# Transformer block on one core: a new order of the attention work in every slot, with half of the transposing products placed singly

## The diff under test

The table `UNITS` and the list `WORK` are replaced by `SLOTS`, one string for each slot in which every piece of work has a word: `S0` and `S1` are the two halves of the scores, each `m` the next part of the product with v, `s10`, `bc4` and so on the units. A product with v of a split pair now has six parts of one 512-column product each; for the other pairs the first and the fourth `m` are the two products and the rest nothing. A unit that is repeated (`qt0 m qt0 m`) is made of parts: each word is one of the four products of a `kt` or `qt`, or one of the two of `xT` and `zT`. `stats`, `rstd`, `norm` and `recip` are words as well, so that these four are placed like the rest. Other engines treat a unit at its last word. The last step, from slot 2 on, and the feed-forward part keep their order.

```diff
-UNITS = [
-    [("s", 4), ("s", 5), ("s", 6), ("s", 7), ("xT", 0), ("qt", 4), ("mT", 1)],
...
+SLOTS = [
+    "S0 s4 s5 m s6 m s7 xT0 xT0 m m S1 m qt4 qt4 m mT1 qt4 qt4",
+    "S0 m s8 S1 m qkv02 qt5 qt5 qt5 qt5 qkv12 m m m m",
...
-STATISTICS_AT, NORMALISE_AT, RECIPROCALS_AT = 4, 6, (5, 2)
-WORK = [("un",), ("scores", 0), ("scores", 1), ("pv", 0), ("pv", 1), ("pv", 2), ("pv", 3)]
...
+def slot_parts(st, s):
+
+    if st.tail and s > 1:
+        parts = [("part", u, part, part == PARTS[u[0]] - 1) for _, u in units(st, s) for part in range(PARTS[u[0]])]
+        return [("recip", 1)] * (s == TAIL_RECIPROCALS_AT) + parts
+    held = {"scores": st.attn, "pv": st.attn if s >= 1 else st.out, "un": st.attn if s >= 2 else st.out,
+            "stats": st.norm, "rstd": st.norm, "norm": st.norm}
+    return [w for w in ORDER[s]
+            if (not st.tail and has(st, w[1]) if w[0] == "part" else not st.tail and (st.attn, st.out)[w[1]] if w[0] == "recip"
+                else held[w[0]])]
+
 def slot_order(st, s):
...
+    return [(PLACE[w[1]], w[1]) if w[0] == "part" else (None, w)
+            for w in slot_parts(st, s) if w[0] != "part" or w[3]]
...
-                    for h in range(2):
-                        for ch in range(C):
-                            ins = pe.matmul(ps[:, h * N + ch * P:h * N + (ch + 1) * P],
-                                            qk_rot[:, ch, first + h, :, :].rearrange("p t d -> p (t d)"),
-                                            ident_r[:, :], start=True, stop=True)
+                    h, ch = part // 2, part % 2
+                    ins = pe.matmul(ps[:, part * P:(part + 1) * P],
+                                    qk_rot[:, ch, first + h, :, :].rearrange("p t d -> p (t d)"),
+                                    ident_r[:, :], start=True, stop=True)
...
-                if part >= 2:
+                if part >= 4:
                     before, batch = SPLIT_PAIRS.index(pair), 0 if s >= 1 else -1
-                    pe.wait_ge(pool_lo_ready, st.count(C * len(SPLIT_PAIRS), C * before + part - 1, batch))
+                    pe.wait_ge(pool_lo_ready, st.count(C * len(SPLIT_PAIRS), C * before + part - 3, batch))
```

More of the change, by code:

```diff
@@ L48, with parsed @@
 EPS = 1e-5
-UNITS = [
[8 rows of a table removed]
-]
-ALL_UNITS = [(slot, u) for slot, units in enumerate(UNITS) for u in units]
+SLOTS = [
[8 rows of a table added]
+]
+def parsed(slots):
+    every, n, found = " ".join(slots).split(), 0, []
+    for text in slots:
+        slot, product = [("un",)], 0
+        for word in text.split():
+            kind = word.rstrip("0123456789")
+            number = word[len(kind):]
+            if kind == "S":
+                slot.append(("scores", int(number)))
+            elif kind == "m":
+                slot.append(("pv", product))
+                product += 1
+            elif kind in ("stats", "rstd", "norm", "recip"):
+                slot.append((kind, int(number or 0)))
+            else:
+                name = (kind, *map(int, number)) if kind == "qkv" else (kind, int(number))
+                slot.append(("part", name, every[:n].count(word), word not in every[n + 1:]))
+            n += 1
+        found.append(slot)
+    return found
+ORDER = parsed(SLOTS)
+ALL_UNITS = [(slot, w[1]) for slot, order in enumerate(ORDER) for w in order if w[0] == "part" and w[3]]
+PARTS = {w[1][0]: w[2] + 1 for order in ORDER for w in order if w[0] == "part" and w[3]}
+PLACE = {u: k for k, (_, u) in enumerate(ALL_UNITS)}
 LATE_UNITS = ([("qt", s) for s in range(4, PAIRS)] + [("s", h) for h in range(4, HEADS)] + [("mT", q) for q in range(1, 4)]
@@ L803, in step @@
                 for s in range(TAIL_SLOTS if st.tail else PAIRS):
[L804 to L807, removed]
-                    if st.norm and s == NORMALISE_AT:
-                        normalise_tokens(st.count(1, 1, 2), 0 if st.number == B - 2 else st.batch(2))
-                    if st.out and s == (TAIL_RECIPROCALS_AT if st.tail else RECIPROCALS_AT[1]):
-                        reciprocals(st, 1, -1)
-                    if st.attn and s == RECIPROCALS_AT[0]:
-                        reciprocals(st, 0, 0)
                     for place, w in slot_order(st, s):
@@ L861, in wait_for_reader, with unit @@
                     pe.wait_ge(x2_ready, st.count(1, 1, of))
-            def unit(st, place, u):
+            def unit(st, place, u, part, last):
                 kind, ps, par = u[0], (tail_ps if st.tail else unit_ps)[bank(st, place)], st.par(ahead(u))
@@ L928, in unit @@
                 if kind == "zT":
-                    pe.wait_ge(z_ready, st.count(1, 1, -1))
-                    for ch in range(C):
-                        ins = pe.transpose(ps[:, ch * P:(ch + 1) * P], z_sb[:, ch * P:(ch + 1) * P], ident[:, :])
-                ins.then_inc(unit_full, 1)
+                    if part == 0:
+                        pe.wait_ge(z_ready, st.count(1, 1, -1))
+                    ins = pe.transpose(ps[:, part * P:(part + 1) * P], z_sb[:, part * P:(part + 1) * P], ident[:, :])
+                if last:
+                    ins.then_inc(unit_full, 1)
             def scores(st, s, jc):
@@ L958, in product_with_v @@
                 if pair not in SPLIT_PAIRS:
[L959 to L960 removed]
+                    if part in (0, 3):
+                        jc = part // 3
                         ins = pe.matmul(o_ps[i][0:DH + 1, :], v_whole[par][:, jc, g, :],
```

57 lines of the change are left out of this document (27 added, 30 removed), and 13 rows, old and new, of tables (SLOTS, UNITS).

## The computation

```
h = layernorm(x) * (1 + ca) + sa
q, k, v = h @ Wq, h @ Wkv          # 16 query heads, 4 key and value heads, 64 wide
q, k = rotary(q), rotary(k)
attn = softmax(q @ k.T * 64**-0.5)
x = x + ga * ((attn @ v) @ Wo + bo)
h = layernorm(x) * (1 + cb) + sb
x = x + gb * (gelu(h @ binarized(w1).T + b1) @ binarized(w2).T + b2)
```

## The kernel as it stood

| | |
|---|---|
| median of 3 runs | 736.14 us |
| the profiled execution | 736.22 us, of which its span 734.4 us |
| mean granted clock of PE | 0.983 |
| busy: PE, DVE, ACT, POOL | 93%, 72%, 75%, 59% |
| the chain that ended last | PE 52%, issue 17%, DVE 16%, POOL 9%, ACT 4% |
| DVE's waits for the DMA of the sums | 57.6 us in all, 16 times |

### One profiled run, no edit

How to read it: one execution, slowest core, us unless ns; L and a number is a source line. 1 busy time by engine, 2 the same in 40 slices (tenths; PEclk the granted TensorE clock), 3 DMA queues, 4 the chain that set the end, 5 groups by cost and what they waited for, 6 DMA issues and landing times.

```text
span 734.4 us, 13498 instructions
## 1 busy us (share of the span) xinstructions
PE 680.9 (93%) x3733; PEld 520.1 (71%) x3733; DVE 530.4 (72%) x1195; ACT 552.7 (75%) x1148; POOL 430.8 (59%) x397
## 2 busy tenths in 40 slices
PE   3489999999999999999999999999999999998897
PEld 3366676776767677777777776767776777776786
DVE  5766777778777777777777877777777777847763
ACT  2569777777787778777777778777877877767686
POOL 0548574857667565757484766756575748643110
PEclk9789999999999999999999999999999999998999
DMA  8021101111101111110111111111111011110111
GB/s 233 11 44 29 33 18 31 32 32 30 30 16 30 30 30 30 30 29 17 29 30 30 30 30 23 23 30 30 30 30 30 17 37 26 31 33 2 36 30 51
DMA packets 31580, 24.75 MB, mean 34 GB/s; under 512 B 16688, under 2 KB 26944, under 8 KB 31552
## 3 DMA queue, kind: packets, MB, share of 16 engines
q1 hardware_dynamic: 31552, 24.40, 15.7%
HBM read 4.47 MB, written 2.10 MB: 9 GB/s over the span
## 4 chain that ended last, share of the span: by engine, by line
PE 52%; issue 17%; DVE 16%; POOL 9%; ACT 4%; DMA 1%; DVEq 1%; SPq 0%; ACTq 0%; POOLq 0%
PE unit_ps L926 8%; PE o_ps L972 7%; DVE o_t L733 5%; PE o_ps L961 4%; PE score_ps L944 4%; PE score_ps L946 4%; PE unit_ps L910 4%; PE unit_ps L899 4%; PE o_ps L1027 4%; POOL probs_lo L485 4%; POOL rot_sum L471 3%; PE unit_ps L883 2%; DVE rot_b L720 2%; PE unit_ps L884 2%; PE unit_ps L885 2%
## 5 line engine op out<-in xcount | busy, mean ns | idle before, releaser
L485 POOL TENSOR_TENSOR probs_lo<-probs,probs_hi 128x512 fp32r<-128x512 f32 x160 | 202.4, 1282 | 51.4 <-ACT probs_hi L621 51.4
L471 POOL TENSOR_TENSOR rot_sum<-rot_a,rot_b 128x512 f32<-128x512 f32 (+1 forms) x96 | 106.2, 1106 | 161.4 <-DVE rot_b L720 161.1
L728 DVE TENSOR_REDUCE w_all<-unit_ps 128x2 f32<-128x512 f32 x256 | 166.4, 684 | 13.9 <-PE unit_ps L910 12.8
L618 ACT ACTIVATE probs<-score_ps 128x512 f32<-128x512 f32 x256 | 147.3, 589 | 4.2 <-PE score_ps L946 0.8
L910 PEld LDWEIGHTS unit_ps<-k_hi,q_hilo 128*128 128x128 f32 x512 | 92.2, 191 | 51.0 <-issue 14.3
L475 POOL TENSOR_TENSOR qk_rot<-rot_sum,qk_rot 128x512 fp32r<-128x512 f32 (+1 forms) x96 | 105.3, 1103 | 26.7 <-ACT qk_rot L570 26.7
L910 PE MATMUL unit_ps<-k_hi,q_hilo 128*128 128x256 f32 x512 | 112.2, 303 | 5.3 <-DVE o_t L733 4.4
L899 PEld LDWEIGHTS unit_ps<-ident_r,qk_rot 128*128 128x128 f32 x640 | 93.2, 193 | 30.8 <-issue 16.1
L733 DVE TENSOR_TENSOR o_t<-o_un,unit_ps 64x256 f32<-64x256 f32 x248 | 103.6, 418 | 13.8 <-PE unit_ps L920 9.6
L944 PE MATMUL score_ps<-q_hilo,k_hi 128*128 128x512 f32 x256 | 108.8, 425 | 1.5 <-DMA q_him<-neg_max_t 1.5
L899 PE MATMUL unit_ps<-ident_r,qk_rot 128*128 128x128 f32 x640 | 101.4, 285 | 1.7 <-POOL qk_rot L475 1.5
(11 more groups left out here) (119 smaller groups left out, 1129.7 us busy)
## 6 DMA issues: line engine op xcount, KB each, us to landing
q_him<-q_hilo SPq DMA_DIRECT2D x64, 256.0 KB
out_x<-w_all SPq DMA_DIRECT2D x16, 128.0 KB, 1.8
xa<-in_L_attn_x SPq DMA_DIRECT2D x3, 640.0 KB, 8.2
q_him<-neg_max_t SPq DMA_DIRECT2D x64, 4.0 KB
w_all<-in_L_attn_Wq SPq DMA_DIRECT2D x1, 512.0 KB, 4.5
w_sb<-in_L_ffn_w SPq DMA_DIRECT2D x2, 256.0 KB, 3.0
wo_sb<-in_L_attn_Wo SPq DMA_DIRECT2D x1, 512.0 KB, 7.1
sums<-o_un SPq DMA_DIRECT2D x32, 8.0 KB, 2.0
```

The lines of the kernel that those rows point to most:

```text
L471: pool.tensor_tensor(total, rot_a[k % 2][:, 0:heads, :], rot_b[k % 2][:, 0:heads, :], ALU.add).then_inc(rot_summed, 1)
L485: pool.tensor_tensor(probs_lo[s % 2][:, jc, :, :], probs[s % 2][:, jc, :, :], probs_hi[s % 2][:, jc, :, :].bitcast(F32), ALU.subtract).the ...
L618: ins = act.activation(probs[s % 2][:, jc, :, :].rearrange("p h i -> p (h i)"), score_ps[jc][:, :], ACT.Exp, scale=SCALE)
L728: dve.tensor_reduce(neg_max[u[1] // 4][:, first:first + C], ps[:, :].rearrange("p (c j) -> p c j", c=C), AX.X, ALU.max, negate=True).then_ ...
```

## Forecast, written ahead of the run

PE was taken as the bound, with 2.25 us of waits in each 39.64 us step. Winning 2.1 us in fourteen steps (29.4) plus 1 for steps 0 and 15 took 736.2 to 706 us, range 699 to 722.

## On the chip

Change in run time: -3.2%.

The changed kernel takes 712.69 us (median of 4 runs, 712.14 to 713.32) against 736.19 us of the kernel before (median of 4 runs beside it); the ratio is 0.9682, 95% interval 0.9665 to 0.9699. That is 23.5 us faster. The forecast was 706, with a range of 699 to 722: right in direction and inside the range, but 30.4 us of gain were forecast, so 6.9 us too many.

The account below looks back on a forecast made before the run.

Parts of the forecast that it names:

- The wait at the first `qkv`: Slot 1: PE waits for DVE's `h_lo`; with `xT` earlier and `qkv` later, 0.81 us a step goes.
- The wait at the end of slot 4: PE waits 1.00 us for DVE's `o_t`; 0.9 counted as won, with a new wait of 0.1 at `mT3`.
- `mT2`: Slot 2: waits 0.30 us for DVE's maximum of head 11; reciprocals behind `s9` gain 0.2 us a step.
- `s0`: Waits 0.14 us for `q` and `k` to be copied out; 0.1 us a step counted as won.
- The single products: `kt0`, `kt1`, `qt0` to `qt2` as single products: price 0, with 0.5 us a step either way.
- the likeliest case: The forecast itself, 706 us: a time of 699 to 713 us, chance 0.62.
- the first rival: Waits return at `mT2`, `mT3` and banks in slots 7 and 0, 1.0 of 2.1 us lost: 720 us, chance 0.28.
- 0.9 us a step for the statistics: Slot 4: statistics behind the maxima no longer hold `o_t`; 0.9 of 1.00 us a step won.
- worth nothing by itself: Slot 5: `recip0` behind `qkv01` moves DVE's 3.56 us wait for the sums' DMA, not on PE's path; gain 0.
- The edges: Step 0 and step 15 together gain 1 us; the step that only prepares taken as 0, bounds -1 and +3.
- The wait changes its name only: Rival: PE waits as long for ACT in slots 4 and 5 as before for DVE: 736 us, chance 0.04.
- Slower, DVE held by POOL: Rival: normalising waits for POOL's root, holding DVE's `qkv01` rotation and slot 6's last parts with v: 744 us, chance 0.06.

Follow-up runs that it names:

- e7: The changed kernel with `mT3` behind `yT0` instead of ahead of it: 710.08 us, ratio 0.9652.
- e9: The new order of units with only the statistics and `recip0` at their new places, root, normalising and `recip1` as before: 714.49 us, ratio 0.9700.
- e10: The changed kernel with `mT3` behind `yT0`, `qkv11` two parts with v earlier, `bc0` ahead of both score pairs and `bc1` between them: 706.58 us, ratio 0.9592.
- the last kernel of the experiments: Against e10, the normalising at the start of slot 6 in the step that only prepares: 707.26 us, ratio 0.9605.

## Review

### Why the prediction was right in kind and 7 us off

**The full steps** (forecast 29.4 us, measured 26.7). The wait at the first `qkv` was worth what was said: 0.81 and a little in the sum, 0.97 when it was put back. The wait at the end of slot 4 went to 0.18 where 0.1 was forecast, and the kernel e7 won half of that. `mT2` gave its 0.2 us (the kernel e9); `s0` has no run of its own, and in the trace its gap is gone. The single products, priced at nothing, gave 0.16 us a step, inside the 0.5 either way. What the sum left out is the new price of slots 7 and 0: the banks behind the `bc` cost 0.36 us a step in the changed kernel (0.15, 0.10 and 0.11 at `s4` to `s6`), which the prediction knew only as part of a rival. The kernel e10 took them away and, with `mT3`, gave 0.42 a step. The 0.16 won and the 0.36 lost make 2.8 us too little in fourteen steps, about the 2.7 that are missing. So the likeliest case held, with a part of the first rival in it.

**The step of the reasoning that failed** is the separate prices of the words: 0.9 us a step for the statistics, and "worth nothing by itself" for `recip0` behind `qkv01`. The second was read off the kernel before, where DVE's wait of 3.56 us costs PE nothing. In the new order, with the rotation of `qkv01` right behind it, moving the statistics alone gave 0.27 us a step, and the wait for the sums held 0.93, which came only when `recip0` moved too. The total came out well because `recip0` was in fact moved, so its cost never arose; for these two terms that is luck. The prediction had seen the mechanism (the rotation held, the low parts late for slot 6) and written it down as the case in which the kernel gets slower, with POOL's root in the part that the DMA of the sums then played in the experiment.

**The edges** (forecast a gain of 1, measured a loss of 3.2): this is the mis-sized term, 4.2 of the 6.9 us; the tail isn't in the sum at all. Three places have their rows. In step 0 the old order in the new form costs 2.1 us (39.31 against 37.17), which used up most of what the new order saves there. In step 15 there are no `qkv`, `kt` and `qt` between the score pairs, so PE is through slot 4 sooner, and DVE, which has all its `o_t` and maxima, is not:

```profile
627.25 0.30 PE L941 MATMUL unit_ps<-ident,w_all 128*128 128x128 f32 x1 [0.97 <-DVE w_all L758]
```

And the tail: the second transposing product of the feed-forward part waits for statistics that stand behind the eight `o_t` of slot 7, which begin late, as `bc0` is behind both score pairs. Before it came 1.78 us behind the first, now 2.70; PE's timeline of the changed kernel and of e10:

```profile
640.61 0.38 PE L1046 MATMUL score_ps<-ident,xn 128*128 128x128 f32 x2
643.31 0.44 PE L1046 MATMUL score_ps<-ident,xn 128*128 128x128 f32 x2 [2.32 <-DVE xn L696]
```

```profile
635.35 0.38 PE L1046 MATMUL score_ps<-ident,xn 128*128 128x128 f32 x2
637.28 0.44 PE L1046 MATMUL score_ps<-ident,xn 128*128 128x128 f32 x2 [1.54 <-DVE xn L696]
```

With `bc0` first it is 1.93 us, and the tail takes 69.4 us instead of 70.3. Of the 1.3 us that the tail lost this is 0.9. The head stays open: the twelve kernels in the new form reach their first score product between 42.5 and 43.7 us, before did at 41.97, and the one experiment on it (the normalising behind the gates) showed no cause. The granted clock doesn't sort them: the kernel with the new words in the old order has a granted clock of 1.00 from 30 to 44 us and is the last of all with 43.74.

**The rivals.** "The wait changes its name only" is out: no wait of PE's products in steps 1 to 14 names ACT or anything else, and of the waits of its weight loads 2.5 us in all name ACT's `q_hilo`. "Slower, DVE held by POOL" didn't come: DVE waits 1.92 us for the root, with the rotation behind it, and the parts with v in slot 6 follow without a gap. Two small sums of the prediction don't come out, and the 706 uses neither: DVE's 530.4 us would be 75% of 704 us, not 77 (its busy time then fell to 515.1, so the share stayed at 72%), and the first rival loses 0.9 us a step, not 1.0, which gives 718.

### What to carry to other kernels

A wait that costs nothing in the old order has no price of its own: ask what will stand behind it in the new one. Here two edits that each save 8 or 9 us saved 27 together, so a change of order is to be judged with all its parts. Undoing or adding one at a time gives prices that hold in that sequence only, since one wait can hide another. And an order with fixed places is tuned for the full steps; the first step, the last one and what follows it have to be priced by themselves, since there the engine with the shorter list changes.

### What the runs showed of the hardware

The granted clock of TensorE in the tail, by stretches (the column behind POOL's is the granted clock, 1.00 being 2.4 GHz and 0.50 being 1.2 GHz). The changed kernel, then the one with `mT3` late:

```profile
640.00:644.00 4.00, 1.42 (x7) 0.55 (x5) 2.96 (x13) 1.04 (x2) 0.97 (x2) 1.00 0.02 2
644.00:648.00 4.00, 2.75 (x14) 2.21 (x15) 2.77 (x16) 3.94 (x7) 0.78 (x2) 0.65 0.00 0
648.00:652.00 4.00, 3.77 (x14) 3.03 (x13) 2.80 (x15) 2.68 (x6) 1.29 (x2) 0.50 0.00 0
```

```profile
638.00:642.00 4.00, 1.60 (x7) 0.93 (x8) 2.93 (x16) 1.43 (x3) 0.70 (x1) 0.87 0.03 6
642.00:646.00 4.00, 3.71 (x16) 3.05 (x16) 2.35 (x13) 3.76 (x7) 1.24 (x2) 0.50 0.00 0
646.00:650.00 4.00, 3.77 (x13) 2.94 (x12) 3.26 (x16) 2.48 (x6) 0.83 (x2) 0.50 0.00 0
```

Both idle on PE for over 2 us at the second transposing product, and both fall to 1.2 GHz behind it, the second kernel earlier: its first feed-forward products, of 256 columns, stand 0.21 us apart instead of 0.11. That costs nothing yet, as PE then waits less for DVE: the fourth transposing product comes 8.76 us behind the first of the tail in the changed kernel and 8.74 in the other. The difference is made up to the fifth, 4.44 us in the changed kernel and 5.23 in the other (of each pair of rows the fourth and the fifth, first those of the changed kernel):

```profile
649.37 0.69 PE L1046 MATMUL score_ps<-ident,xn 128*128 128x128 f32 x2 [0.23 <-DVE xn L696]
...
653.81 0.38 PE L1046 MATMUL score_ps<-ident,xn 128*128 128x128 f32 x2
```

```profile
646.91 0.69 PE L1046 MATMUL score_ps<-ident,xn 128*128 128x128 f32 x2 [0.23 <-DVE xn L696]
...
652.14 0.38 PE L1046 MATMUL score_ps<-ident,xn 128*128 128x128 f32 x2
```

There PE has work without a wait. In the changed kernel the clock is back at 2.4 GHz by 652 us, 11.4 behind the first product of the tail; in the other the mean from 650 to 656 us is 0.90, so it is back near 651.2, 13.0 behind it. The tail is 71.0 us against 70.3, as much as step 15 had saved. The kernel e9 has the same pattern (4th to 5th 5.03 us, tail 70.9). Why the clock was down longer in these was not tried and stays open.

A small operation of DVE (128x16) takes 0.17 us by itself, and beside POOL's operations 0.47 and 1.22 in the changed kernel, 0.71 in the kernel before and 1.24 in the last kernel of the experiments. In slot 2 of the changed kernel, where POOL is idle, it is 0.17 again. Moving it helps where it finds POOL idle, and otherwise trades one neighbour for another.
